# One of eight product-key heads: 16 rows per token fetched by indirect transfers, in place of a dense product over all 4,096 rows

**Profile.** How to read it: one execution, slowest core, us unless ns; L and a number is a source line. 1 busy time by engine, 2 the same in 40 slices (tenths; PEclk the granted TensorE clock), 3 DMA queues, 4 the chain that set the end, 5 groups by cost and what they waited for, 6 DMA issues and landing times.

```text
span 7678.5 us, 117782 instructions
## 1 busy us (share of the span) xinstructions
PE 6728.5 (88%) x28237; PEld 4047.6 (53%) x28237; DVE 5343.9 (70%) x18493; ACT 4362.7 (57%) x8758; POOL 846.0 (11%) x1950
## 2 busy tenths in 40 slices
PE   5224795367999999999999999999999999999998
PEld 4224453244555555555555555555555555555555
DVE  2352354556777777777777777777777777777776
ACT  2121342235666666666666666666666666666665
POOL 2126203440000000000000000000000000000000
PEclk8556897688999999999999999999999999999998
DMA  4536343342111111111111112111211121121111
GB/s 140 137 71 238 108 132 84 83 105 68 40 39 39 46 39 40 46 39 40 39 47 39 39 35 51 40 39 34 52 39 35 39 50 38 36 51 40 34 40 44
DMA packets 376909, 459.94 MB, mean 60 GB/s; under 512 B 155579, under 2 KB 350299, under 8 KB 373932
## 3 DMA queue, kind: packets, MB, share of 16 engines
q1 hardware_dynamic: 357068, 424.39, 21.4%
q0 software_dynamic: 19168, 27.92, 1.4%
HBM read 234.20 MB, written 72.99 MB: 40 GB/s over the span
## 4 chain that ended last, share of the span: by engine, by line
PE 66%; DVE 6%; issue 3%; ACT 2%; DMA 0%; SPq 0%; DVEq 0%; POOL 0%; ACTq 0%; POOLq 0%
PE mem_ps_kv L1969 43%; PE mem_ps_z L1958 12%; PE mem_ps_c L2030 3%; DVE mem_wt L2209 3%; ACT mem_ex L2078 2%; PE mem_ps_c L2015 1%; PE mem_ps_s L2005 1%; DVE mem_ps_s L2232 1%; PE mem_ps_s L2015 1%; PE mem_ps_a L1997 1%; PE mem_ps_c L2022 1%; PE mem_ps_s L2022 1%; PE mem_ps_a L1985 1%; PE mem_ps_a L1984 1%; PE mem_ps_a L1990 1%
## 5 line engine op out<-in xcount | busy, mean ns | idle before, releaser
L1969 PE MATMUL mem_ps_kv<-mem_wt,mem_table 128*128 128x488 f32 x9216 | 4577.7, 578 | 76.2 <-DVE mem_wt L2209 57.7
L2078 ACT ACTIVATE mem_ex<-mem_ps_z,mem_lift 128x488 f32<-128x488 f32 x4608 | 3061.2, 666 | 1338.4 <-PE mem_ps_z L1958 1255.8
L2209 DVE SCALAR_TENSOR_TENSOR mem_wt<-mem_ps_z,mem_ex 128x488 f32<-128x488 f32 x4608 | 3043.6, 662 | 1029.0 <-ACT mem_ex L2078 883.5
L1958 PE MATMUL mem_ps_z<-mem_Zc,mem_pick 128*128 128x488 f32 x4610 | 3107.0, 674 | 29.3 <-issue 17.6
L1969 PEld LDWEIGHTS mem_ps_kv<-mem_wt,mem_table 128*128 128x128 f32 x9216 | 1697.5, 190 | 1084.5 <-DVE mem_wt L2209 571.9
L1958 PEld LDWEIGHTS mem_ps_z<-mem_Zc,mem_pick 128*128 128x128 f32 x4610 | 878.0, 190 | 753.1 <-issue 753.1
L2297 POOL TENSOR_TENSOR mem_cand<-mem_lists 122x64 f32<-122x64 f32 (+4 forms) x725 | 150.8, 243 | 4281.5 <-DVEq L2152 4281.5
L2030 PEld LDWEIGHTS mem_ps_c<-mem_vv,mem_PT 91*91 91x91 f32 x3108 | 294.5, 162 | 122.6 <-issue 122.6
L2030 PE MATMUL mem_ps_c<-mem_vv,mem_PT 91*91 91x64 f32 x3108 | 290.3, 243 | 1.7 <-ACT mem_PT L2099 1.7
L2249 DVE SCALAR_TENSOR_TENSOR mem_acc<-mem_ps_c,mem_sm,mem_acc 91x64 f32<-91x64 f32 x777 | 192.9, 274 | 118.3 <-PE mem_ps_c L2030 116.8
L2094 ACT ACTIVATE mem_pr<-mem_ps_c,mem_mx 91x91 f32<-91x91 f32 (+1 forms) x518 | 187.6, 365 | 129.1 <-DVEq L2239 129.1
(11 more groups left out here) (305 smaller groups left out, 7062.4 us busy)
## 6 DMA issues: line engine op xcount, KB each, us to landing
mem_Zc<-mem_Zh SPq DMA_DIRECT2D x580, 122.0 KB
mem_Zc<-mem_Zl SPq DMA_DIRECT2D x580, 122.0 KB
mem_xc<-x3T_halves SPq DMA_DIRECT2D x518, 136.5 KB
moe_w<-w SPq DMA_DIRECT2D x42, 704.0 KB
tok_patches<-in_patches SPq DMA_DIRECT2D x32, 588.0 KB, 6.3
route_raw<-in_tableT SPq DMA_DIRECT2D x8, 2048.0 KB
table<-route_new SPq DMA_DIRECT2D x8, 2048.0 KB, 12.0
mem_table<-table SPq DMA_DIRECT2D x32, 512.0 KB
```

The source lines that it names most:

```text
L1958: mm(ps_z[(b * NT4 + n) % RING][:, 0:BLK], pick[:, n % NT8], Zc[:, b % 2, n // NT8], start=True, stop=True).then_inc(z_done, 1)
L1969: last = mm(ps_kv[b % 2][:, 0:BLK], table[:, n], wt[:, (b * NT4 + n) % RING], start=n == 0, stop=n == NT4 - 1)
L2078: run(ex[:, k], ps_z[k][:, 0:BLK], ACT.Exp, bias=lift[:, 0:1]).then_inc(ex_ready, 1)
L2209: stt(wt[:, k], ps_z[k][:, 0:BLK], 0.0, ex[:, k], ALU.is_ge, ALU.mult).then_inc(wt_ready, 1)
```

**Starting point.**

- time, median of 3 runs: 7678.69 us (7673.47 to 7680.43)
- time of the profiled execution, its span: 7680.3 us, 7678.5 us
- busy share of the span: PE, DVE, ACT, POOL: 88%, 70%, 57%, 11%
- from 4000 to 4640 us: PE, DVE, ACT, POOL busy: 632.30, 504.62, 426.94, 32.09 us
- chain that ended last: `product` L1969, `z_sum` L1958: 43%, 12% of the span

**Task.**

```python
q = (x @ Wq).reshape(b, n, HEADS, DIM) * DIM ** (-0.5)
# _pk: per token and head, two lists of 64 scores
scores, idx = jax.lax.top_k(sim, 16)                     # the best 16 of each list
score = scores[0][..., :, None] + scores[1][..., None, :]
final_scores, pk_idx = jax.lax.top_k(score, 16)          # the best 16 of the pairs
final_scores = softmax(final_scores)
...
k = einsum('bnhk,bnhkd->bnhd', kv_scores, keys_table[ind])
v = einsum('bnhk,bnhkd->bnhd', kv_scores, values_table[ind])
sim = where(causal, einsum('bihd,bjhd->bhij', q, k), neg)
out = einsum('bhij,bjhd->bhid', softmax(sim), v)
return out.reshape(b, n, HEADS * DIM) @ Wo
```

**Change tried.** Seven heads stay dense. For the eighth, the tokens go in 28 units of 312 (three pieces of 104 tokens, one token per partition), four units per dense head. A unit is scored on TensorE, its 16 rows per token are found on VectorE with their positions (`max_index`), the row numbers are picked by a match against all 50 candidates (VectorE and GpSimd), and 16 indirect transfers per piece fetch one row per token from `lone_rows`. ScalarE scales each fetched row, GpSimd adds the 16 in a tree, and the sums go through DRAM to be laid out by sample. The attention windows become 36 per dense head of 16 slots, every ninth of the eighth head; after the last slot, `attend_last` runs 146 slots with nine windows. Its output goes to a buffer of its own in DRAM and is added to the result at the end. Blocks of the input for the scores are read back from DRAM (`xb`) rather than kept on chip, and a window's last additions move to the first slots of the next window.

```diff
-SPAN = NBLK * NT4 // NB
-LATE = 3
+DENSE = HEADS - 1
+GROUPS = 4
+PER = NB // GROUPS + 1
+WINDOWS = GROUPS * PER
+SPAN = NBLK * NT4 // WINDOWS
+LATE = 4
+UNITS = GROUPS
+UCH = 3
+UC = NB * TOK // (UNITS * DENSE * UCH)
+UNIT0 = (0, 4, 9, 13)
-C_INVERT, C_ADD = 12, (16, 16, 17)
+C_INVERT, C_ADD = 12, (0, 0, 1)
+U_PICK = ((2, 21), (2, 23), (3, 8))
+U_FETCH, U_SCALE, U_TREE, U_STORE = (3, 18), (4, 8), (5, 8), (5, 15)
+U_LISTS = [(0, n) for n in (7, 14, 15, 16, 17, 18, 20, 21, 22, 23, 24)] + [(1, n) for n in (6, 7, 14, 15)]
+U_MATCH = ((2, 18), (2, 20), (2, 21))
+U_ROW = ((2, 24), (3, 7), (3, 14))
...
         def slots(eng, body):
-            with eng.Fori(0, HEADS) as h:
+            with eng.Fori(0, DENSE) as h:
...
-            for k in range(LATE):
-                for n in range(SPAN):
-                    step(HEADS, k, n)
+            for slot in range((LATE + UNITS + 1) * SPAN + 2):
+                step(DENSE, slot // NT4, slot % NT4, slot // SPAN, slot % SPAN)
...
 # scalar
+                if 0 <= c < UCH and 0 <= k < TOPK:
+                    g = 3 * q + c
+                    if k == 0:
+                        act.wait_ge(fetched[g % 2], fetched_at(h, g))
...
+                    at = fetch[:, g % 2, k]
+                    run(at, at, ACT.Copy, scale=share[:, q % 2, c, k:k + 1]).then_inc(mulled, 1)
...
 # vector
+                for c in range(UCH):
+                    if (r, n) == U_MATCH[c]:
+                        step(dve_l, tt(match[:, c], number[:].unsqueeze(1).broadcast_to((UC, TOPK, NCAND)),
+                                       placed[:, c].unsqueeze(2).broadcast_to((UC, TOPK, NCAND)), ALU.is_equal))
+                    if (r, n) == U_ROW[c]:
...
+                        step(dve_l, nc.vector.tensor_reduce(row[:, c], match[:, c], AX.X, ALU.max))
...
             def low_part(k):
                 v.wait_ge(high_x, k + 1)
-                tt(xs[C:128, part(k)], kvT[C:128, part(k)], xs[C:128, part(k)].bitcast(F32), ALU.subtract)\
+                tt(xs[C:128, held_part(k)], kvT[C:128, part(k)], xs[C:128, held_part(k)].bitcast(F32), ALU.subtract)\
...
 # gpsimd
+                if 0 <= c < UCH and k < TOPK:
+                    p = 3 * q + c
+                    if k == 0:
+                        g.wait_ge(tree_done, at_piece(h, p, 1, 2))
...
+                    g.indirect_dma_start(fetch[:, p % 2, k], None, d["lone_rows"],
+                                         bass.IndirectOffsetOnAxis(ap=ids[:, q % 2, c, k:k + 1], axis=0))\
+                        .then_inc(fetched[p % 2], 16)
...
+                    if k == 0:
+                        g.wait_ge(mulled, at_piece(h, p, 16, 80))
+                        g.sem_inc(held, 1)
+                        tt(at[:, 0:4], at[:, 0:4], at[:, 8:12], ALU.add).then_inc(tree_step, 1)
...
+                        tt(kv_l[:, p % 2], at[:, 0], at[:, 1], ALU.add).then_inc(tree_done, 1)
...
+            def body(h, b, n, k, p):
+                select(h, *select_at(b, n))
+                for q, r in units(h, b):
+                    unit(h, q, r, n)
...
-            with g.Fori(0, HEADS * NBLK + 1) as b:
-                sums(b)
-                shift(b)
```

More of the change, by code:

```diff
@@ L17 @@
 I32 = mybir.dt.int32
+U32 = mybir.dt.uint32
 ACT = mybir.ActivationFunctionType
@@ L1783, in stage_memory @@
         PT = m.sb("PT", [CP, 2, TOK])
+        xb = m.sb("xb", [128, 2, BLK], F32R)
+        xu = m.sb("xu", [128, UT], F32R)
+        score_l = m.sb("score_l", [128, 2, 2 * NK], F32R)
+        S_l = m.sb("S_l", [UC, UCH, 2 * NK])
+        rest_l = m.sb("rest_l", [UC, UCH, 2 * NK])
+        lists_l = m.sb("lists_l", [UC, UCH, 2, TOPK])
+        found = m.sb("found", [UC, UCH, 2, TOPK], U32)
+        keys_l = m.sb("keys_l", [UC, UCH, 2, TOPK])
+        cand_l = m.sb("cand_l", [UC, UCH, NCAND])
+        cand2_l = m.sb("cand2_l", [UC, UCH, NCAND])
+        rows_l = m.sb("rows_l", [UC, UCH, NCAND])
+        best_l = m.sb("best_l", [UC, UCH, TOPK])
+        place = m.sb("place", [UC, UCH, TOPK], U32)
+        placed = m.sb("placed", [UC, UCH, TOPK])
+        terms_l = m.sb("terms_l", [UC, UCH, TOPK])
+        sum_l = m.sb("sum_l", [UC, UCH])
+        share = m.sb("share", [UC, 2, UCH, TOPK])
+        row = m.sb("row", [UC, UCH, TOPK])
+        ids = m.sb("ids", [UC, 2, UCH, TOPK], I32)
+        number = m.sb("number", [UC, NCAND])
+        kv_l = m.sb("kv_l", [UC, 2, 128])
+        kvr = m.sb("kvr", [CP, 2, CH, 128])
+        o_l = m.sb("o_l", [CP, 2, CH, C])
+        fetch = m.sb("fetch", [UC, 2, TOPK, 128])
+        match = m.sb("match", [UC, UCH, TOPK, NCAND])
         ps_z = [m.ps(f"ps_z{k}", [128, 512]) for k in range(RING)]
@@ L1817, in stage_memory @@
         part = lambda k: slice(k * XPART, (k + 1) * XPART)
+        EARLY = NB - 8
+        summed = kvT[0:CP, 0:NB * CH * C].rearrange("p (b c e) -> p b c e", c=CH, e=C)
+        held_part = lambda k: part(k % 2)
         even = [CP + 1, 2 * CP, TOK + 1]
@@ L1836, in at_window, with at_unit, at_piece, fetched_at @@
         def at_window(h, k, each=1, more=0):
-            return h * (NB * each) + (k * each + more)
+            return h * (WINDOWS * each) + (k * each + more)
+        def at_unit(h, q, each=1, more=0):
+            return h * (UNITS * each) + (q * each + more)
+        def at_piece(h, g, each=1, more=0):
+            return h * (UNITS * UCH * each) + (g * each + more)
+        def fetched_at(h, g):
+            return at_piece(h, 0, 8 * 16, ((g + 2) // 2 + 1) * 256 - 224 if g % 2 == 0 else ((g + 1) // 2 + 1) * 256)
+        def kv_out_at(h, g):
+            return at_piece(h, 0, 8, ((g + 2 + g % 2) // 2 + 1) * 16)
+        def o_out_at(h, j):
+            return at_unit(h, 0, 8, ((j + j % 2) // 2 + 1) * 16)
+        def units(h, b):
+            for u in range(UNITS):
+                r = (b - UNIT0[u]) % NBLK
+                if r < 8:
+                    q = u if b >= UNIT0[u] else u - UNITS
+                    if type(h) is not int or (b < NBLK and q < 0):
+                        yield q, r
+        def lone(h, k):
+            if k < 0:
+                return True, -1
+            if type(h) is int:
+                return k >= LATE, k - LATE
+            return k % PER == PER - 1, k // PER
+        def dense_index(h, k):
+            return k if type(h) is int else k - k // PER
         def select_at(b, n):
@@ L1847, in last_block @@
         def last_block(h, k):
+            k = dense_index(h, k)
             s = sample(k)
@@ new lines, in load_rows @@
+            def load_rows(h, k):
+                alone, j = lone(h, k)
+                if alone:
+                    q = j - 1
+                    if type(h) is int:
+                        q = -(-TOK * (h * UNITS + j) // UT) - 1 - h * UNITS
+                    for c in (1, 2):
+                        g = 3 * q + c
+                        sp.wait_ge(kv_out[g % 2], kv_out_at(h, g + 2))
+                        sp.sem_inc(held, 1)
+                    sp.wait_ge(v_ready, at_window(h, k))
+                    sp.sem_inc(held, 1)
+                    sp.dma_start(kvr[:, j % 2], d["lone_samples"][h * UNITS + j]).then_inc(kvr_in, 16)
@@ new lines, in store_out, with unit @@
+            def store_out(h, k):
+                alone, j = lone(h, k)
+                if alone:
+                    sp.wait_ge(added, at_window(h, k, 1, 2))
+                    sp.sem_inc(held, 1)
+                    sp.dma_start(d["lone_out"][h * UNITS + (j + 1)], o_l[:, j % 2]).then_inc(o_out[j % 2], 16)
+            def unit(h, q, r, n):
+                if (r, n) == U_LOAD:
+                    sp.wait_ge(scored_l, at_unit(h, q, 1, 1))
+                    sp.sem_inc(held, 1)
+                    for j in range(2):
+                        sp.dma_start(xu[j * C:(j + 1) * C].bitcast(F32), d["x3T_units"][h * UNITS + q, j])\
+                            .then_inc(xu_in, 16)
+                c = r - U_STORE[0]
+                if 0 <= c < UCH and n == U_STORE[1]:
+                    g = 3 * q + c
+                    sp.wait_ge(tree_done, at_piece(h, g, 1, 4))
+                    sp.sem_inc(held, 1)
+                    sp.dma_start(d["lone_units"][h * (UNITS * UCH) + (g + UCH)], kv_l[:, g % 2])\
+                        .then_inc(kv_out[g % 2], 16)
@@ L1917, in _ @@
+            sp.wait_ge(pad_out, 32)
+            for j in range(2):
+                sp.wait_ge(halves_out[j], XPARTS * 16)
             for k in range(2):
-                load_xc(k)
+                load_xc(0, k)
             def body(h, b, n, k, p):
+                if n == 1:
+                    sp.wait_ge(scored, at_block(h, b, 1, 1))
+                    sp.sem_inc(held, 1)
+                    t0 = TOK + (b + 2) % NBLK * BLK
+                    for j in range(2):
+                        sp.dma_start(xb[j * C:(j + 1) * C, b % 2].bitcast(F32), d["x3T_halves"][:, j, t0:t0 + BLK])\
+                            .then_inc(xb_in[b % 2], 16)
@@ L1936, in body @@
                     sp.sem_inc(held, 1)
```

(181 more changed lines are left out.)

249 lines of the change are left out of this document (205 added, 44 removed).

**Forecast.** TensorE was taken to set the pace in the memory stage, at 1.04 us per dense slot. 7679 - 599 - 35 + 75 + 15 + 90 = 7225 us, rounded to 7230 us, range 7090 to 7430 us.

**After the run.** Faster: a run takes 4.5% less time than it did.

The time after is 7334.97 us (median of 4 runs, 7332.91 to 7339.26), against 7678.79 us before (a fourth run came to the three above): a ratio of 0.9554, 95% interval 0.9538 to 0.9571. That is 344 us faster, inside the forecast's range and 105 us above its 7230 us.

The account below looks back on a forecast made before the run.

Parts of the forecast that it names:

- 576 slots at 1.04 us: Memory stage, TensorE's path: one head's 18 x 32 dense slots go, taking off 599 us.
- 35 us for the selection: TensorE: the head's selection work goes, about 35 us net of 28 small score products replacing it, an estimate.
- the attention of its 32 samples stays: Dense loop: the removed head's attention remains, spread over the seven dense heads, so no time was taken off for it.
- I allow 90 us: Dense slots: VectorE, busier with searches and sweeps, delays TensorE in some slots, match sweeps first; 90 us added.
- The forecast said 88%: VectorE: nearly the same work in an eighth fewer slots, going from about 79% to about 88% busy.
- GpSimd kept up with a gather per slot: GpSimd: 1,344 gathers, near 1.3 us each with gaps, one per slot of about 1.27 us; it keeps up.
- The rival, gathers of 2.1 us: GpSimd: gathers slow while VectorE is busy, overrunning by 690 us, ending about 7920 us; chance of slower 0.08.
- The tail was put at 75 us more: After the last slot: nine attention windows run alone instead of three; 75 us more, net of windows leaving the dense part.
- the start at 15 us: Start of the kernel: it waits for the staged halves, 15 us more.

**Why the prediction was right in direction and 105 us low.**

**What made the kernel faster.** One of eight passes of the dense loop is gone. With all work of the eighth head's lookup left out, the dense loop took 5152.1 us in place of 5871.4 us: 719 us less. The lookup's work then lengthened that loop by 297 us, to 5449.3 us (290 us in the medians, 7044.87 to 7334.97 us), the tail after the loop grew by 71 us and the loop began 8 us later: 719 - 297 - 71 - 8 = 343 us are left.

**The slots removed.** The forecast took off 576 slots at 1.04 us, 599 us, and 35 us for the selection, 634 us. The removal measured 719 us. The step that failed is "the attention of its 32 samples stays": that left some 100 of a head's 733.9 us on TensorE's path. Of the 32 windows 28 moved into the dense heads, four to each, and a dense head took 733.9 us with 32 windows and 736.0 us with 36: some 15 us over seven heads. The traces show one place where room was made: TensorE's product waited 57.7 us for VectorE's multiply before, 7.2 us per head, and 19.7 us, 2.8 us per head, with 36 windows and no lookup. The new windows also differ in length (16 slots in place of 18) and in where their additions stand; which of these made the room was not tried. The two figures are not quite alike either: the 35 us were net of the lookup's own score products, which the run without the lookup's work leaves out too. So what they cost is part of the delay below.

**The delay of the dense slots.** This is the term that was mis-sized: "I allow 90 us". It measured 290 us in the medians. The forecast put it on VectorE alone, by its mean load; run by run it is spread over several engines. (The lookup goes in 28 units of 312 tokens, four to a dense head; a block is 32 slots.)

- With VectorE's sweeps over 16 x 50 candidates left out (and GpSimd's multiplication in them) the kernel took 7250.77 us, 84 us less. With GpSimd's multiplication alone cut to a sixteenth it took 7305.08 us, 30 us less, although the turns of the loop over the heads became 12 us longer in that run; in the blocks that hold the sweeps it saved 49 us, where leaving the sweeps out saved 87 us.
- With all of VectorE's work for the lookup left out it took 7220.89 us, so the 45 searches per unit and the rest cost only 30 us more. They stand in slots that the dense heads' searches leave free; the sweeps, at 0.98 us beside a multiply of 0.66 us, fit in no slot.
- With 15 of 16 scalings on ScalarE left out it took 7266.86 us, 68 us less. The forecast had no term for them. A scaling takes 0.396 us beside an exponential of 0.665 us, 1.06 us in a slot of 1.04 us: no room is left for anything else on ScalarE. Most of the delay arises where there is something else: the first two of the 16 slots also hold the attention's own exponentials. These slots, timed from one start of VectorE's multiply to the next, took 204.5 us in all with the scalings and 157.4 us with one of 16, which is 47 us of the 71 us by which the loop became shorter.
- With one gather of 16 it took 7316.74 us, 18 us less, most of it at the turns of the loop over the heads (36.0 us for all six with the gathers, 22.6 us with one of 16).

Two scalings beside the attention's exponentials (`mem_pr`), in the timeline of after:

```profile
4684.86 0.40 ACT L2325 ACTIVATE mem_pr<-mem_ps_c,mem_mx 91x182 f32<-91x182 f32 x1
...
4685.25 0.39 ACT L2349 ACTIVATE mem_fetch<-mem_fetch,mem_share 104x128 f32<-104x128 f32 x1
4685.55 0.66 ACT L2303 ACTIVATE mem_ex<-mem_ps_z,mem_lift 128x488 f32<-128x488 f32 x1
...
4686.10 0.48 ACT L2325 ACTIVATE mem_pr<-mem_ps_s,mem_mx 91x273 f32<-91x273 f32 x1
4686.23 0.67 DVE L2471 SCALAR_TENSOR_TENSOR mem_wt<-mem_ps_z,mem_ex 128x488 f32<-128x488 f32 x1 [0.30 <-ACT mem_ex L2303]
...
4686.56 0.40 ACT L2349 ACTIVATE mem_fetch<-mem_fetch,mem_share 104x128 f32<-104x128 f32 x1
...
4686.85 0.66 ACT L2303 ACTIVATE mem_ex<-mem_ps_z,mem_lift 128x488 f32<-128x488 f32 x1
4686.95 0.19 PEld L2162 LDWEIGHTS mem_ps_kv<-mem_wt,mem_table 128*128 128x128 f32 x1 [0.50 <-DVE mem_wt L2471]
```

VectorE's multiply waits 0.30 us for its exponential, and TensorE's weight load behind it 0.50 us for the multiply.

The sweeps with VectorE's rest, the scalings and the gathers come to 114 + 68 + 18 = 200 us of 290 if they add; no run took ScalarE's and VectorE's parts away together, short of all. Some 90 us were not run apart. The traces place 42 us of them: at each unit's start TensorE makes six score products and ScalarE copies the scores, and the two slots right behind took 113.3 us in all (28 units), against 71.1 us with all of the lookup's work left out. In the five runs that left out only a part of that work they took 112.8 to 113.4 us. That the products and the copy are the cause is read from the timeline; no run left them out alone. The timeline of after around one of them:

```profile
4681.72 0.26 PE L2252 MATMUL mem_ps_a<-mem_score_l,mem_xu 128*104 128x128 f32 x1
...
4682.09 0.49 ACT L2337 ACTIVATE mem_S_l<-mem_ps_a 104x384 f32<-104x384 f32 x1 [0.75 <-PE mem_ps_a L2252]
...
4682.48 0.66 ACT L2303 ACTIVATE mem_ex<-mem_ps_z,mem_lift 128x488 f32<-128x488 f32 x1
...
4683.17 0.67 DVE L2471 SCALAR_TENSOR_TENSOR mem_wt<-mem_ps_z,mem_ex 128x488 f32<-128x488 f32 x1 [0.78 <-ACT mem_ex L2303]
```

ScalarE idles 0.75 us for the scores, copies them for 0.49 us, and only then runs the exponential for which VectorE's multiply has waited 0.78 us. The forecast had put these products inside its 35 us and left the copy out. The cause of the other 48 us or so stays open.

**VectorE's load.** The forecast said 88%; 82% of the stretch from 4000 to 4640 us was measured (526.52 of 640 us). It was lower than forecast, in part because the delay itself makes the heads longer, and the delay was larger: the mean load said little about it.

**What held.** GpSimd kept up with a gather per slot (0.986 us each). The rival, gathers of 2.1 us that overrun its next duty for the dense heads, did not happen: the longest of all gathers took 1.219 us, and with 1,276 of them fewer only 18 us came back. The tail was put at 75 us more and measured 71, the start at 15 us and measured 8.

The total is nearer than its terms, by luck: two errors on the dense loop partly cancelled. By the profiled executions 719 us went where 634 us were forecast, and 297 us came back where 90 us were; with the tail 4 us and the start 7 us below the forecast, the time should lie 297 - 90 - 85 - 4 - 7 = 111 us above the sum of 7225 us, and it lies 110 us above it.

**What to carry to other kernels.**

Where three engines pass a tile along in a fixed slot, an addition is better priced slot by slot: what an engine does in that slot anyway, plus the addition, against the slot's length. Here the mean load of VectorE hid it. Small operations in slots with room cost little (45 searches per unit, 30 us together with VectorE's other small steps), while those that meet other work in their slot delayed the whole chain (the sweeps 84 us, the scalings 68 us). And work that moves into other heads' slots should be checked against a run before it is charged in full: here 28 more attention windows cost some 15 us.

**What the hardware showed that was not expected.**

VectorE's operations on SBUF can be held by GpSimd's elementwise work. The first match of each unit ran with no multiplication on GpSimd beside it and took 0.983 to 0.993 us. The third began 0.59 us into one of 1.74 us and took 1.991 to 2.011 us, in all 28 units. With that multiplication cut to a sixteenth, all 84 matches took 0.978 to 0.994 us. A negation of three numbers per partition went from 165 to 167 ns before to a median of 212 ns, and back to a median of 167 ns with the multiplication cut, while the multiply that reads PSUM and one SBUF input stayed at a median of 664 ns (666 before). The negation's line before, after, and with the multiplication cut:

```profile
L2237 DVE TENSOR_SCALAR mem_mx<-mem_mx x259: 165/165/167, 1787.6 to 7657.9; 91x3 f32<-91x3 f32 x130
```

```profile
L2527 DVE TENSOR_SCALAR mem_mx<-mem_mx x261: 164/212/2573, 1792.2 to 7314.4; 91x3 f32<-91x3 f32 x131
```

```profile
L2527 DVE TENSOR_SCALAR mem_mx<-mem_mx x261: 165/167/2598, 1793.2 to 7282.1; 91x3 f32<-91x3 f32 x131
```

The longest, of 2.6 us, is there with and without that multiplication and is not part of this. The Trainium skill says in "GPSIMD Engine Reference", section 1, Specifications, that GpSimd shares its SBUF interfaces with VectorE and contends with instructions that have two SBUF inputs or run in a two-port mode. The match has two SBUF inputs, and the trace agrees: 2.0 us beside GpSimd's multiplication, 0.98 us free of it.

The scaling of 104 x 128 elements took 396 ns on ScalarE: it has a quarter of the exponential's elements per partition (128 of 488) and takes 60% of its time (0.396 of 0.665 us). The Trainium skill, "ScalarE: Activation LUTs", section What ACT_TABLE_LOAD costs, gives about 280 ns plus 0.833 ns per element for an instruction with one per-partition pointer operand. An estimate by that formula for 128 elements is 387 ns; the trace agrees, with 396 ns.
